# Splits in two halves, another step table, 16 KB raw rows over 64 partitions, and another order of the loads

**Trace summary.** One profiled execution on the slowest core, in us unless ns is written; L12 is line 12 of the kernel. 1 busy time (PEld: TensorE's weight loads), 2 busy tenths in 40 slices (PEclk: granted clock), 3 DMA queues, 4 the chain that ended last, 5 costly groups with the idle time before them and its releaser, 6 DMA issues.

```text
span 946.4 us, 18429 instructions
## 1 busy us (share of the span) xinstructions
PE 737.2 (78%) x6294; PEld 420.2 (44%) x6294; DVE 483.2 (51%) x1304; ACT 661.5 (70%) x679; POOL 307.2 (32%) x353
## 2 busy tenths in 40 slices
PE   0387338776597898989898988888989798987766
PEld 0286113233254464646464646454646454553222
DVE  4752765385443646464545555454555455543152
ACT  0122027677476888888878887887888787889893
POOL 9000006776622232323233333333232223231231
PEclk9999996799899999999999999999999999999797
DMA  7623649789298887979797979697969696948382
GB/s 213 246 89 133 119 71 199 180 156 238 84 172 221 136 222 139 220 141 215 145 203 159 210 157 194 166 177 186 181 175 154 202 149 203 145 122 125 63 244 79
DMA packets 137311, 156.92 MB, mean 166 GB/s; under 512 B 13150, under 2 KB 106744, under 8 KB 136696
## 3 DMA queue, kind: packets, MB, share of 16 engines
q1 hardware_dynamic: 129704, 140.87, 69.4%
q0 software_dynamic: 4352, 8.95, 3.3%
q10 hardware_dynamic: 3152, 5.82, 1.6%
HBM read 106.85 MB, written 48.75 MB: 164 GB/s over the span
## 4 chain that ended last, share of the span: by engine, by line
PE 25%; DMA 15%; ACT 10%; DVE 9%; SPq 9%; issue 5%; POOL 1%; ACTq 0%; POOLq 0%
DMA a_parts<-partsA 7%; DMA w<-w_transposed_b 7%; PE pv L697 6%; ACT S L863 6%; PE raw L647 5%; ACT raw L854 4%; PE pv L777 3%; PE misc L784 3%; SPq L1266 3%; DVE rest L909 2%; PE misc L777 2%; DVE oT L980 1%; PE pv L722 1%; PE pv L744 1%; SPq L1220 1%
## 5 line engine op out<-in xcount | busy, mean ns | idle before, releaser
L863 ACT ACTIVATE S<-raw,par 128x1024 f32<-128x1024 f32 x320 | 355.6, 1111 | 154.5 <-PE raw L647 154.4
L854 ACT ACTIVATE raw<-raw 128x1024 f32<-128x1024 f32 x320 | 326.0, 1019 | 39.5 <-PE raw L636 39.5
L647 PE MATMUL raw<-QS,LK 63*128 63x512 bf16 (+3 forms) x1024 | 203.8, 311 | 33.6 <-ACT S L863 32.3
L636 PE MATMUL raw<-QS,RK 48*128 48x512 bf16 (+3 forms) x1024 | 204.3, 312 | 18.4 <-DMA RK<-k_parts 18.4
L697 PE MATMUL pv<-S,V 128*32 128x512 f32 (+3 forms) x2048 | 180.6, 474 | 15.2 <-POOL S L1140 11.3
L1137 POOL TENSOR_SCALAR_AFFINE_SELECT S<-S 128x512 f32<-128x512 f32 x64 | 40.5, 633 | 359.3 <-ACT S L863 359.1
L647 PEld LDWEIGHTS raw<-QS,LK 63*128 63x128 f16 x1024 | 73.2, 96 | 166.2 <-ACT S L863 99.6
L980 DVE COPY oT<-pv 128x512 f32<-128x512 f32 x64 | 44.2, 691 | 119.3 <-PE pv L697 119.3
L1162 POOL DMA_INDIRECT y_by_token<-ysb,idt x72 | 69.6, 966 | 81.2 <-DVE ysb L975 67.0
L697 PEld LDWEIGHTS pv<-S,V 128*32 128x32 f32 x2048 | 53.9, 114 | 77.2 <-issue 59.5
L636 PEld LDWEIGHTS raw<-QS,RK 48*128 48x128 bf16 x1024 | 75.1, 97 | 28.8 <-DMA RK<-k_parts 19.4
(11 more groups left out here) (196 smaller groups left out, 870.6 us busy)
## 6 DMA issues: line engine op xcount, KB each, us to landing
w<-w_transposed_b SPq DMA_DIRECT2D x72, 320.0 KB, 4.2
w<-w_transposed_b SPq DMA_DIRECT2D x72, 258.0 KB, 4.6
QS<-q_parts SPq DMA_DIRECT2D x48, 256.0 KB
RK<-k_parts SPq DMA_DIRECT2D x48, 256.0 KB
QS<-a_parts SPq DMA_DIRECT2D x16, 480.0 KB, 5.9
QS<-ah_parts SPq DMA_DIRECT2D x16, 480.0 KB, 8.1
q_parts<-partsQ SPq DMA_DIRECT2D x16, 384.0 KB, 2.8
k_parts<-partsK SPq DMA_DIRECT2D x16, 384.0 KB, 2.6
```

The costliest lines, as they stand in the source:

```text
L636: m = mm(raw[n % NBUF][:, col:col + T - qs], RK[b % 2][:, h, kt * P:(kt + 1) * P], QS[b % 2][0:RK_ROWS, h, qs:T], start=col // T not in ba ...
L647: yield mm(raw[n % NBUF][:, col:col + T - qs], LK[b % 2][LIN0:ROWS, kt * P:(kt + 1) * P], QS[b % 2][LIN0:ROWS, h, qs:T], start=False, stop ...
L854: nc.scalar.activation(x, x, ACT.Tanh).then_inc(t_done, 1)
L863: nc.scalar.activation(S[:, Q % 2, c, :], raw[n % NBUF][:], ACT.Exp, scale=par[:, 0:1]).then_inc(e_done, 1)
```

**Starting point.**

| what | before |
|---|---|
| median of 3 runs | 949.53 us (948.93 to 955.43) |
| the profiled execution | 948.03 us |
| its span | 946.4 us |
| TensorE / ScalarE / VectorE / GpSimd busy | 737.2 / 661.5 / 483.2 / 307.2 us |
| mean granted TensorE clock | 0.954 |
| DMA packets, bytes | 137311, 156.92 MB |
| of these, packets under 2 KB | 106744 |
| SyncE's queue, share of 16 engines' span | 69.4% |

**Computes.**

```python
xn = layernorm(x)
# attention: 16 heads of 8
raw = einsum('bhid,bhjd->bhij', q, k)
scores = alpha * tanh(raw / beta)
soft = tanh(xn @ hex_w.T)                    # 6 codes a token
scores = scores + lam * (soft @ soft.T) / 2
hexc = tanh(xn @ q6_w.T)                     # 6 codes a token
scores = scores + einsum('bid,hde,bje->bhij', hexc, Mh, hexc) / 6 * 2 * sigmoid(s)
attn = softmax(where(causal, scores, -inf))
att = (attn @ v) @ out_w.T
# experts: F = 512
idx = argmax(xn @ Wr.T + br)
y = relu(xn @ W1[idx].T + b1[idx]) @ W2[idx].T + b2[idx]
return x + att + y
```

**Change tried.** Four things. (1) A split is cut in `split_top` (copy of the top part, and the rest, which frees the bank) and `split_rest` (the other two parts), and the second half is done at the end of the step, by `finish`. The codes are split in step 2, and not ahead of the mixed split. (2) The step table is new: codes in step 0 in misc, mixed in step 3, q in step 4 in `pv`, v in step 5, the w jobs up to five steps earlier, and y2A and most jobs of group B earlier or in the other bank. (3) The parts of q, k and a lie in DRAM without the gap of 32 elements between rows of 512, so that the 16 heads' rows of one head dimension are one run of 16 KB. Each raw load writes 16 such rows, to every fourth partition of 0 to 63; partitions 3, 7, ... 63 of QS and RK are zeroed in the setup, and the raw matmuls contract over 64 rows and not 48. (4) SyncE takes stores and loads in another order. A second wait is added ahead of `load_a`.

```diff
+SPREAD = 4
-RK_ROWS = NTERM * HD
+RK_ROWS = SPREAD * 2 * HD
-GAP = 32
-        qp_d = nc.dram_tensor("q_parts", [2, 3, P, T + GAP], BF16, kind="Internal").ap()
+        qp_d = nc.dram_tensor("q_parts", [2, 3, P, T], BF16, kind="Internal").ap()
...
+            for stack in QS + RK:
+                for i in range(H // 4):
+                    act.dma_start(stack[SPREAD - 1:RK_ROWS:SPREAD, i * 4:i * 4 + 4, :].rearrange("r h n -> r (h n)"),
+                                  zeros[0:RK_ROWS // SPREAD, 0:2 * T].bitcast(BF16)).then_inc(rows_clear, 16)
...
-ATTN_JOBS = [(0, "p", "k"), (0, "m", "q"), (3, "m", "codes"), (5, "m", "mixed"), (10, "m", "v")]
+ATTN_JOBS = [(0, "p", "k"), (0, "m", "codes"), (3, "m", "mixed"), (4, "p", "q"), (5, "m", "v")]
-W_JOBS = [(1, "m", "w0"), (4, "m", "w1"), (7, "m", "w2"), (9, "m", "w3"), (11, "m", "w4"), (13, "m", "w5"), (16, "m", "w6"),
-          (19, "m", "w7")]
-F_JOBS = [(1, "m", "fxA"), (4, "m", "h0A"), (5, "p", "h1A"), (9, "p", "h2A"), (9, "m", "y0A"), (10, "p", "y1A"), (13, "m", "y2A"),
-          (11, "m", "fxB"), (14, "p", "h0B"), (14, "m", "h1B"), (15, "p", "h2B"), (15, "m", "y0B"), (18, "m", "y1B"), (19, "m", "y2B")]
+W_JOBS = [(1, "m", "w0"), (2, "m", "w1"), (4, "m", "w2"), (7, "m", "w3"), (9, "m", "w4"), (11, "m", "w5"), (13, "m", "w6"),
+          (15, "m", "w7")]
+F_JOBS = [(1, "m", "fxA"), (4, "m", "h0A"), (5, "p", "h1A"), (9, "p", "h2A"), (9, "m", "y0A"), (10, "p", "y1A"), (10, "m", "y2A"),
+          (11, "m", "fxB"), (13, "m", "h0B"), (14, "p", "h1B"), (14, "m", "h2B"), (15, "p", "y0B"), (18, "m", "y1B"), (19, "m", "y2B")]
...
-                if i == 4 and b + 1 < B:
+                if i == 1 and b + 1 < B:
                     codes(b)
...
-            def split(name, b, ps, bank, n):
+            def split_top(name, b, ps, bank):
...
                 v.tensor_copy(top, ps[:]).then_inc(split_chain, 1)
-                dve.wait_ge(split_chain, chain + 1)
+                dve.wait_ge(split_chain, split_count(name, b) + 1)
                 v.tensor_tensor(rest[:], ps[:], top, ALU.subtract).then_inc(used[bank], 1)
+
+            def split_rest(name, b, bank, n):
...
                 dve.wait_ge(used[bank], n + 1)
                 v.tensor_copy(mid, rest[:]).then_inc(split_chain, 1)
-                dve.wait_ge(split_chain, chain + 2)
+                dve.wait_ge(split_chain, split_count(name, b) + 2)
                 v.tensor_tensor(low, rest[:], mid, ALU.subtract).then_inc(split_ok[name], 1)
...
+                finish(b, jobs_at(b, i, "p") + jobs_at(b, i, "m"))
+                if i == 2 and b + 1 < B:
+                    split_codes(b)
...
                 for i, t in enumerate(Q_PAIRS):
-                    sp.dma_start(QS[pn][2 * i * HD:2 * (i + 1) * HD],
-                                 qp_d[pn, t:t + 2, :, 0:T].rearrange("t (d h) n -> (t d) h n", h=H)).then_inc(raw_in[pn], 16)
+                    sp.dma_start(QS[pn][i:RK_ROWS:SPREAD].rearrange("r h n -> r (h n)"),
+                                 qp_d[pn, t:t + 2].rearrange("t (d h) n -> (t d) (h n)", h=H)).then_inc(raw_in[pn], 16)
...
             def load_a(bn):
                 pn = bn % 2
+                if bn >= 2:
+                    sp.wait_ge(lin_full, (bn - 1) * STEPS)
...
-                sp.dma_start(QS[pn][LIN0:LIN0 + NLIN * NE6],
-                             ap_d[pn, :, :, 0:T].rearrange("t (e h) n -> (t e) h n", h=H)).then_inc(lin_in[pn], 16)
+                sp.dma_start(QS[pn][LIN0:LIN0 + NLIN * NE6].rearrange("r h n -> r (h n)"),
+                             ap_d[pn].rearrange("t (e h) n -> (t e) (h n)", h=H)).then_inc(lin_in[pn], 16)
...
                 if kind == "ffn":
                     k = (b - F_FROM) * 2
+                    ahead = b + 1 < F_TO
+                    store_k(bn)
                     load_rows(k + 1)
+                    store_codes(bn)
                     load_k(bn)
+                    store_a(bn)
+                    load_w1(k + 1, 0)
+                    store_q(bn)
+                    load_a(bn)
+                    load_w1(k + 1, 1)
                     load_q(bn)
-                    store_codes(bn)
-                    load_w1(k + 1, 0)
-                    load_w1(k + 1, 1)
-                    store_a(bn)
-                    load_a(bn)
-                    load_w1(k + 1, 2)
-                    load_w2(k + 1, 0)
-                    load_w2(k + 1, 1)
                     bank, n = TURN[b, "v"]
                     sp.wait_ge(full[bank], n + 1)
                     load_x(b + 2)
-                    ahead = b + 1 < F_TO
+                    load_w1(k + 1, 2)
+                    for i in range(FG):
+                        load_w2(k + 1, i)
                     if ahead:
                         load_rows(k + 2)
-                    load_w2(k + 1, 2)
-                    if ahead:
                         for i in range(FG):
                             load_w1(k + 2, i)
                         load_w2(k + 2, 0)
```

More of the change, by code:

```diff
@@ L81, in build @@
         m_d = nc.dram_tensor("mix", [H, NE6 * NE6], F32, kind="Internal").ap()
-        qp_d = nc.dram_tensor("q_parts", [2, 3, P, T + GAP], BF16, kind="Internal").ap()
-        kp_d = nc.dram_tensor("k_parts", [2, 3, P, T + GAP], BF16, kind="Internal").ap()
-        ap_d = nc.dram_tensor("a_parts", [2, NLIN, HAM0, T + GAP], BF16, kind="Internal").ap()
+        qp_d = nc.dram_tensor("q_parts", [2, 3, P, T], BF16, kind="Internal").ap()
+        kp_d = nc.dram_tensor("k_parts", [2, 3, P, T], BF16, kind="Internal").ap()
+        ap_d = nc.dram_tensor("a_parts", [2, NLIN, HAM0, T], BF16, kind="Internal").ap()
         ah_d = nc.dram_tensor("ah_parts", [2, NLIN, NE6, T], BF16, kind="Internal").ap()
@@ L103, in build @@
         LK = [sb(f"LK{i}", [ROWS, T], F16) for i in range(2)]
+        RK = [sb(f"RK{i}", [RK_ROWS, H, T], BF16) for i in range(2)]
         V1 = [sb(f"V1_{i}", [P, TT, H, HP]) for i in range(2)]
@@ L146, in setup @@
     posu, etile, flag, mean, rstd, S, V1 = (g[k] for k in ("posu", "etile", "flag", "mean", "rstd", "S", "V1"))
-    QS, LK, raw, pv, misc = (g[k] for k in ("QS", "LK", "raw", "pv", "misc"))
+    QS, LK, RK, raw, pv, misc = (g[k] for k in ("QS", "LK", "RK", "raw", "pv", "misc"))
     turn = [raw[2][:, i * T:(i + 1) * T] for i in range(2)]
@@ L161, in setup @@
         pe_small, small_out, dve_chain, pool_chain = sem("pe_small"), sem("small_out"), sem("dve_chain"), sem("pool_chain")
+        rows_clear = sem("rows_clear")
         b1_ok, b1_out, b2_out = sem("b1_ok"), sem("b1_out"), sem("b2_out")
@@ L281, in _ @@
             act.wait_ge(ones_in, 32)
+            act.wait_ge(rows_clear, 16 * 4 * (H // 4))
             act.wait_ge(cleared, 16 * NCLEAR)
@@ L534, in layer @@
     z, wqkvT, woT, hexT, mixS, par, ident, S = (g[k] for k in ("z", "wqkvT", "woT", "hexT", "mixS", "par", "ident", "S"))
-    QS, LK, V1, raw, pv, misc = (g[k] for k in ("QS", "LK", "V1", "raw", "pv", "misc"))
+    QS, LK, RK, V1, raw, pv, misc = (g[k] for k in ("QS", "LK", "RK", "V1", "raw", "pv", "misc"))
     xt_d, qp_d, kp_d, ap_d, ah_d, hp_d = (g[k] for k in ("xt_d", "qp_d", "kp_d", "ap_d", "ah_d", "hp_d"))
@@ L545, in sem @@
             return ctx.enter_context(nc.semaphore(name))
-        RK = [sb(f"RK{i}", [RK_ROWS, H, T], BF16) for i in range(2)]
         xTr = [sb(f"xTr{i}", [P, T]) for i in range(2)]
@@ L897, in _, with split_count @@
             v.memset(hidden[:], 0.0).then_inc(hidden_ok, 1)
-            def split(name, b, ps, bank, n):
-                k = {"a": 0, "q": 1, "k": 2}[name] if b < 0 else {"k": 0, "q": 1, "a": 2}[name]
-                chain = ((b + 1) * 3 + k) * 2
+            def split_count(name, b):
+                k = {"a": 0, "q": 1, "k": 2}[name] if b < 0 else {"k": 0, "a": 1, "q": 2}[name]
+                return ((b + 1) * 3 + k) * 2
+            def split_top(name, b, ps, bank):
                 parts = {"q": partsQ, "k": partsK, "a": partsA}[name]
-                top, mid, low = (parts[:, i, :] for i in PLACE)
+                top = parts[:, PLACE[0], :]
                 if b >= 0:
@@ L907, in split @@
                 v.tensor_copy(top, ps[:]).then_inc(split_chain, 1)
-                dve.wait_ge(split_chain, chain + 1)
+                dve.wait_ge(split_chain, split_count(name, b) + 1)
                 v.tensor_tensor(rest[:], ps[:], top, ALU.subtract).then_inc(used[bank], 1)
+            def split_rest(name, b, bank, n):
+                parts = {"q": partsQ, "k": partsK, "a": partsA}[name]
+                mid, low = (parts[:, i, :] for i in PLACE[1:])
                 dve.wait_ge(used[bank], n + 1)
                 v.tensor_copy(mid, rest[:]).then_inc(split_chain, 1)
-                dve.wait_ge(split_chain, chain + 2)
+                dve.wait_ge(split_chain, split_count(name, b) + 2)
                 v.tensor_tensor(low, rest[:], mid, ALU.subtract).then_inc(split_ok[name], 1)
@@ L932, in take @@
                 dve.wait_ge(full[bank], n + 1)
[L933 to L937, removed]
```

(68 more changed lines are left out.)

**Estimate beforehand.** Neither TensorE nor ScalarE was taken as full; the change acts in about 6 us lost per steady batch where they hold each other up. 17 + 7 + 2 - 6 = 20 us less gives 930 us, 8 times in 10 between 911 and 948.

**After the run.** The edit saved 4.1% of the run time.

The changed kernel takes 909.01 us (median of 4 runs, 907.68 to 911.49) against 949.23 us before (946.8 to 955.43): ratio 0.959, 95% interval 0.9547 to 0.9634, so 40 us less. That is twice the forecast and outside its range, though by 2 us only.

A forecast was written before the change was run, and what follows sets the result against it.

The forecast's parts named there:

- the term for the loads: Group B's weight load and TensorE's 15.3 us weight waits: linear rows two steps earlier and 16 KB rows return perhaps 7 us.
- The 33.6 us in which transposes waited for their bank: First feed-forward transposes finding misc taken, 26 waits of 1.3 us: the wait should go, half, 17 us, coming off the end.
- VectorE's crowded steps 3 to 5: Mixed split, q split, two hidden tiles and v on VectorE: charged 0.4 us a batch, 6 us against the gain.
- The prologue's wait for the k rows: In the prologue, TensorE's 18.4 us wait for the k rows may shrink by 2 us.
- The slow ending: 16 KB rows land slower, VectorE's crowded steps hold banks 2.6 us in 14 batches: about 966 us; slower by over 1%: 0.11.
- The reading that neither TensorE nor ScalarE was full: Steady batch of 48.75 us: ScalarE needs 42.6 us, about 6 us lost where TensorE and ScalarE hold each other up.
- the chain through the linear store and the weights: Group B's weight load, issued behind the linear rows, lands after 7.60 us; the chain passes through both.
- The sum: Bank wait 17, loads 7 and prologue 2, less 6 for VectorE's crowded steps: 20 us less, 930 us.

**Why the prediction was wrong.**

Main cause, shown: the 16 rows of each q and k load were dealt over every fourth of 64 partitions, where they had lain in 16 adjacent ones. On the kernel before, with its 1 KB packets, its step table and its order of loads, this (with the 64-row contraction and the new buffer place that came with it) took 908.7 us against 947.2 us (ratio 0.9579, 0.9535 to 0.9623); the whole change took 909.0. With the 64-row contraction and the new buffer place but adjacent rows the kernel took 955.7 us, and with every second of 32 partitions 911.3 us, so it is neither the contraction nor the width of the spread. Every third of 48 partitions gave half (930.2 us). What fits all of these is crowding: how many rows fall in one group of four partitions, taken with the group 32 further (four of a load when adjacent, two when dealt). Whether it counts within one load or over the three loads of a stack (eight rows against six) was not separated.

The mechanism, as a steady batch shows it: the same bytes in the same packets took 10,509 us of DMA engine time (packet times added up) before and 8,903 us dealt, 100 us less for each of the 16 engines. The q rows land after 11.6 us adjacent and 7.0 us dealt (medians, both with the 64-row contraction). So the linear parts' store, issued behind them, met full engines before (DMA share 1.16 at 121 GB/s) and half free ones dealt (0.46): it landed after 6.30 us in the chain before; dealt, the load that waits for it is issued 3.2 us after the store. The expert weights behind it land after 3.6 and 3.2 us, not 4.2 and 4.6. DMA's 15% and SyncE's 9% of the chain became 0%, with the rows dealt alone and in the whole change. More than half of the gain lies ahead of the steady batches: with the rows dealt alone the first k product starts at 128.9 us, not 133.4, and batch 3 at 288.7, not 310.0. In batch 2 the chain before runs through the same store (10.33 us) and weights (6.41 us); batches 0 and 1 were not followed wait by wait. The granted clock rose there as well (0.85 in batches 0 to 2 before, 0.89 with the rows dealt alone, 0.90 in the whole change).

Point by point:

- The step that failed is the term for the loads. The forecast gave the earlier linear rows and the 16 KB rows together "perhaps 7 us"; the new layout alone (dealt rows of 16 KB, with the step table and the order of before) brought 37 us (911.7 us). It took the length of the packets for the matter and passed over the dealing. Long rows in adjacent partitions bring 21 us (926.0 against 947.2), dealt rows in short packets 38.5, both together 37: they do not add.
- The 33.6 us in which transposes waited for their bank were all put down to the feed-forward transposes behind the q split, and priced at 17 us. That reading was wrong: 16.3 us are theirs, 14.3 us are those of the merge transposes behind the mixed split. Both went, and with the rest of the table they brought some 3 us: with the layout alone the kernel still waited 35.4 us there and took 911.7 us against 909.0. Taking the feed-forward part away in the kernel before, by moving those transposes one step, made it slower (957.2 us against 948.4, 95% interval of the ratio 1.0052 to 1.0208): TensorE's waits for weights rose from 15.3 to 36.4 us.
- The step table, the halves and the order of loads were counted as a gain on their own. Without the new layout they cost 45 us (993.4 against 948.4): TensorE then waited 41.6 us for weights. The forecast had no step for this.
- VectorE's crowded steps 3 to 5 were charged with 6 us. A charge of this kind is real, but the halves prevent most of it: with whole splits the changed kernel took 930.2 us, some 21 us more. Of the crowding itself 15.1 us of waiting behind the q split are left in the changed kernel.
- The prologue's wait for the k rows was to shrink by 2 us and shrank by 5.1 (18.4 to 13.3 us).
- The slow ending, that 16 KB rows might land more slowly, did not come: dealt, long k rows land after 4.3 us (in the changed kernel) and short ones after 4.8; adjacent, long ones after 6.7 and short ones after 6.8. Its price does not add up either: 14 splits of 2.6 us are 36 us, and less half of the forecast gain of 20 us that gives about 976 us, not 966.
- The reading that neither TensorE nor ScalarE was full was right (ScalarE was busy 40.5 us of a batch of 48.75; the forecast's 42.6 us adds up passes whose records overlap), and so was the chain through the linear store and the weights. The sum then trusted TensorE's wait table, where weights had only 15.3 us, more than that chain, where DMA had 15% of the span and SyncE's queue 9%; with the new layout alone both fell to 0%.

Still open: why the new table is so much worse with slow loads. Its jobs were not taken apart from the halves and the order of the queue in that layout.

**What to carry to other kernels.**

Look at which partitions a DMA of few rows writes, before its packet length: deal 16 rows over every second of 32 partitions, or every fourth of 64, and not over 16 adjacent ones. The zero rows that this puts into a contraction cost little against it (0.7% for the 64-row contraction with its buffer place, 4.2% gained in all). Where the chain of waits runs through transfers, price those transfers first; a wait that the table lists elsewhere may hand its time on to them, and a schedule that pays where the loads land early can cost where they land late. A large change should be priced part by part: here one part alone had all the gain, and the new table with its halves and order of loads cost 45 us without the new layout.

**What the runs showed of the hardware.**

- For equal bytes and packets, DMA engine time depended on the target partitions of 18% of the bytes (the q and k loads, 96 of 256 KB, 25 of 140.87 MB on the queue): 10,509 us adjacent, 10,125 at every third of 48, 8,978 at every second of 32 and 8,903 at every fourth of 64.
- Transfers that were not changed could gain too: with the q and k rows at every fourth partition the weights' median landing fell from 4.2 and 4.6 us to 3.6 and 3.2 us. At every second of 32 it was 4.2 and 3.2 us, so only one of the two gained there.
- 1 KB against 16 KB packets: 30,240 fewer packets saved 795 us of engine time with adjacent rows (10,509 to 9,714) and 398 us with dealt rows (8,903 to 8,505), 26 and 13 ns a packet; in the second case the kernel did not gain by it (911.7 against 908.7 us).
- A contraction over 64 rows took what one over 48 took: the raw matmuls have a median of 322 ns and a mean of 312 ns in both (adjacent rows).
